# Feed-forward products taken as five float32r matmuls in place of two float32 ones, with the turns of z and h moved behind the down product

### What does this kernel compute?

```python
# y is the causal attention's projected output, added to its input
h = rmsnorm(y, g2)
t2 = x_mid + y + gelu(h @ w1.T) @ w2.T          # w1: 768 x 192
z = layernorm(t2)                               # 8192 x 192
sig = sigmoid(z @ Wg.T)                         # 32 experts
topk_idx = top_k(sig + e_bias, 6)               # slots and gates of the experts follow from it
shared = (silu(z @ Wsg) * (z @ Wsu)) @ Wsd      # Wsg, Wsu: 192 x 928
out = t2 + shared                               # the expert phase adds the routed part
```

### Which lines change?

Every activation and weight of the four products with K = 192 is split into a high piece (rounded to float32r) and a low piece (what is left, as float32r). The pieces are stacked to 128 rows, so that high x high, low x high and high x low of the 192 channels fill five float32r matmuls per product. The turns read 128 columns each, so that the second bank holds channels 64 to 191. Per turned tile ScalarE writes three high copies and VectorE two subtractions. The turn of z of half n comes in the same half, behind the down product, and the turn of the next h behind the slot sums. The weights are loaded in six stacked pieces each into space of `hidden` and `inter`, and are split once on ScalarE and VectorE.

```diff
+F32R = mybir.dt.float32r
...
+    GROUPS = 3
+    PARTS = 5
+    HALF = P // 2
+    TERMS = ((0, 0), (1, 0), (2, 1), (3, 1), (4, 2))
...
-        w1 = sb("w1", [CHUNK, CHUNKS, FFN_CHUNKS * P])
+        w1 = sb("w1", [P, PARTS, FFN_CHUNKS * P])
         w2 = sb("w2", [P, FFN_CHUNKS, C])
-        gain = sb("gain", [CHUNK, CHUNKS])
-        w_route = sb("w_route", [CHUNK, CHUNKS, EXPERTS])
+        gain = sb("gain", [P, GROUPS])
...
+        h_t = sb("h_t", [P, 4, BANK])
...
+        w1_raw = hidden[:, :, :].rearrange("p k t -> p (k t)")[:, 0:GROUPS * FFN_CHUNKS * P].rearrange("p (g f) -> p g f", g=GROUPS)
+        route_raw = hidden[:, :, :].rearrange("p k t -> p (k t)")[:, GROUPS * FFN_CHUNKS * P:GROUPS * (FFN_CHUNKS * P + EXPERTS)].rearrange("p (g f) -> p g f", g=GROUPS)
+        shared_raw = inter[:, :, :].rearrange("p k t -> p (k t)")[:, 0:GROUPS * SHARED_CHUNKS * SHARED_CHUNK].rearrange("p (g f) -> p g f", g=GROUPS)
...
+                def load_stacked(to, of, loaded, slow=False):
+                    for part, pieces in enumerate((((0, 0, 0, CHUNK), (CHUNK, 1, 0, P - CHUNK)),
+                                                   ((0, 0, 0, HALF), (HALF, 1, P - CHUNK, HALF)),
+                                                   ((0, 0, HALF, CHUNK - HALF), (CHUNK - HALF, 1, 0, CHUNK)))):
+                        for at, c, row, count in pieces:
+                            sp.dma_start(to[at:at + count, part:part + 1], of[row:row + count, c:c + 1], allow_slow_non_contiguous=slow).then_inc(loaded, 16)
...
+                load_stacked(gain[:, :], d["g2"], w1_loaded, True)
+                load_stacked(w1_raw, d["w1"], w1_loaded)
+                load_stacked(route_raw, d["w_route"], w1_loaded)
+                for to, of in ((ident[:, :], d["ident"]),):
                     sp.dma_start(to, of).then_inc(w1_loaded, 16)
+                load_stacked(shared_raw, d["w_gate"], gate_loaded)
                 for to, of in ((w2[:, :, :], d["w2"]),
-                               (w_route[:, :, :], d["w_route"]), (route_bias[:, :], d["route_bias"]),
-                               (w_gate[:, :, :], d["w_gate"]), (w_up[:, :, :], d["w_up"]), (w_down[:, :, :], d["w_down"]),
+                               (route_bias[:, :], d["route_bias"]), (w_down[:, :, :], d["w_down"]),
...
+                sp.wait_ge(high_split, 3)
+                sp.wait_ge(low_split, 3)
+                load_stacked(shared_raw, d["w_up"], up_loaded)
...
-                        tr = nc.tensor.transpose(ps_turn[0:CHUNK, c, t * P:(t + 1) * P], of[:, t, c * CHUNK:(c + 1) * CHUNK], ident[:, :])
+                        tr = nc.tensor.transpose(ps_turn[:, c, t * P:(t + 1) * P], of[:, t, c * HALF:c * HALF + P], ident[:, :])
...
-                        for c in range(CHUNKS):
-                            mm = nc.tensor.matmul(ps_big[:, k % 2, :], w1[:, c, k * P:(k + 1) * P], h_t[:, c, :], start=(c == 0), stop=(c == CHUNKS - 1))
+                        for part, side in TERMS:
+                            mm = nc.tensor.matmul(ps_big[:, k % 2, :], w1[:, part, k * P:(k + 1) * P].bitcast(F32R), h_t[:, side, :].bitcast(F32R),
+                                                  start=(part == 0), stop=(part == PARTS - 1))
...
-                        for c in range(CHUNKS):
-                            mm = nc.tensor.matmul(logits[:, t * EXPERTS:(t + 1) * EXPERTS], z_t[:, c, t * P:(t + 1) * P], w_route[:, c, :],
-                                                  start=(c == 0), stop=(c == CHUNKS - 1))
+                        for part, side in TERMS:
+                            mm = nc.tensor.matmul(logits[:, t * EXPERTS:(t + 1) * EXPERTS], z_t[:, side, t * P:(t + 1) * P].bitcast(F32R),
+                                                  w_route[:, part, :].bitcast(F32R), start=(part == 0), stop=(part == PARTS - 1))
...
-                            for c in range(CHUNKS):
-                                mm = nc.tensor.matmul(ps_big[0:SHARED_CHUNK, bank, :], weights[:, c, k * SHARED_CHUNK:(k + 1) * SHARED_CHUNK], z_t[:, c, :],
-                                                      start=(c == 0), stop=(c == CHUNKS - 1))
+                            for part, side in TERMS:
+                                mm = nc.tensor.matmul(ps_big[0:SHARED_CHUNK, bank, :], weights[:, part, k * SHARED_CHUNK:(k + 1) * SHARED_CHUNK].bitcast(F32R),
+                                                      z_t[:, side, :].bitcast(F32R), start=(part == 0), stop=(part == PARTS - 1))
...
                 y_stage(0, 0, True)
-                pe.wait_ge(w1_loaded, 16 * 3)
-                pe.wait_ge(w1_ready, CHUNKS)
+                pe.wait_ge(w1_loaded, W1_LOADS)
+                pe.wait_ge(high_split, 2)
+                pe.wait_ge(low_split, 2)
+                h_turn(0, 0)
 
                 def half(b, n, first, last):
                     opening = first and n == 0
                     if not opening:
-                        z_turn(b, n - 1)
+                        if first:
+                            pe.wait_ge(high_split, 4)
+                            pe.wait_ge(low_split, 4)
                         route_stage(b, n - 1)
-                    h_turn(b, n)
                     f1_stage(b, n, first)
                     if opening:
                         pe.wait_ge(consts_loaded, consts)
...
                     if not opening:
                         s1_stage(b, n - 1, False)
                         s2_stage(b, n - 1, False)
+                    z_turn(b, n)
+                    if not opening:
                         slot_stage(b, n - 1, first, False)
+                    if not final:
+                        h_turn(b, n + 1)
 
                 in_loop(pe, half)
...
+                def take_low(b, n, terms, turned, high, low, used, last_use):
+                    dve.wait_ge(used.sem, last_use)
+                    dve.wait_ge(turned.sem, turned.after(b, n * CHUNKS))
+                    dve.wait_ge(high.sem, high.after(b, n * 3))
+                    nc.vector.tensor_tensor(terms[0:HALF, 1, :].bitcast(F32R), ps_turn[0:HALF, 0, :], terms[0:HALF, 0, :], ALU.subtract).then_inc(low.sem, 1)
+                    dve.wait_ge(turned.sem, turned.after(b, n * CHUNKS + 1))
+                    dve.wait_ge(high.sem, high.after(b, n * 3 + 2))
+                    nc.vector.tensor_tensor(terms[:, 2, :].bitcast(F32R), ps_turn[:, 1, :], terms[:, 3, :], ALU.subtract).then_inc(low.sem, 1)
...
+                def low_of(parts, raw):
+                    nc.vector.tensor_tensor(parts[:, 1:4:2, :].bitcast(F32R), raw[:, 0:2, :], parts[:, 0:3:2, :], ALU.subtract).then_inc(low_split, 1)
...
+                dve.wait_ge(w1_ready, GROUPS)
+                dve.wait_ge(w1_loaded, W1_LOADS)
+                dve.wait_ge(high_split, 1)
+                low_of(w1, w1_raw)
+                dve.wait_ge(high_split, 2)
+                low_of(w_route, route_raw)
+                dve.wait_ge(gate_loaded, 16 * 6)
+                dve.wait_ge(high_split, 3)
+                low_of(w_gate, shared_raw)
+                h_lows(0, 0)
...
+                    if opening:
+                        dve.wait_ge(up_loaded, 16 * 6)
+                        dve.wait_ge(high_split, 4)
+                        low_of(w_up, shared_raw)
                     if not opening:
                         out_stage(b, n - 1)
+                    z_lows(b, n)
+                    if not (last and n == 1):
+                        h_lows(b, n + 1)
...
-                    nc.gpsimd.tensor_scalar(w1[:, c, :], w1[:, c, :], gain[:, c:c + 1], None, ALU.mult).then_inc(w1_ready, 1)
+                pool.wait_ge(w1_loaded, W1_LOADS)
+
+                for c in range(GROUPS):
+                    nc.gpsimd.tensor_scalar(w1_raw[:, c, :], w1_raw[:, c, :], gain[:, c:c + 1], None, ALU.mult).then_inc(w1_ready, 1)
...
+                def take_high(b, n, terms, turned, ready):
+                    act.wait_ge(turned.sem, turned.after(b, n * CHUNKS))
+                    nc.scalar.copy(terms[:, 0, :].bitcast(F32R), ps_turn[:, 0, :]).then_inc(ready.sem, 1)
+                    act.wait_ge(turned.sem, turned.after(b, n * CHUNKS + 1))
+                    nc.scalar.copy(terms[:, 3, :].bitcast(F32R), ps_turn[:, 1, :]).then_inc(ready.sem, 1)
+                    nc.scalar.copy(terms[HALF:P, 1, :].bitcast(F32R), ps_turn[HALF:P, 1, :]).then_inc(ready.sem, 1)
+
+                def high_of(parts, raw):
+                    nc.scalar.copy(parts[:, 0:5:2, :].bitcast(F32R), raw).then_inc(high_split, 1)
...
+                high_of(w1, w1_raw)
+                high_of(w_route, route_raw)
+                act.wait_ge(gate_loaded, 16 * 6)
+                high_of(w_gate, shared_raw)
                 scale_h(0, 0)
+                copy_h_t(0, 0)
...
                 def half(b, n, first, last):
                     opening = first and n == 0
                     if not opening:
-                        copy_z_t(b, n - 1)
                         take_score(b, n - 1)
```

(110 more changed lines are left out.)

### What did one profiled run look like?

One profiled execution on the slowest core, in us unless ns is written; L12 is line 12 of the kernel. 1 busy time (PEld: TensorE's weight loads), 2 busy tenths in 40 slices (PEclk: granted clock), 3 DMA queues, 4 the chain that ended last, 5 costly groups with the idle time before them and its releaser, 6 DMA issues. The chain is left out here.

```text
span 5119.8 us, 94796 instructions
## 1 busy us (share of the span) xinstructions
PE 4473.5 (87%) x28016; PEld 2746.0 (54%) x28016; DVE 3292.6 (64%) x6576; ACT 2724.5 (53%) x4193; POOL 2099.8 (41%) x1240
## 2 busy tenths in 40 slices
PE   7746999999999999478798999999799999999798
PEld 3323555555555555355444454444455556655587
DVE  8758999999999999465688888888322232222100
ACT  2224888888888887254677777777322222221000
POOL 6538999999999999443100000000100000000121
PEclk9977999999999999698899999999799999999655
DMA  4542222222222211387311111111211011100342
GB/s 141 172 153 71 79 66 75 65 76 69 76 72 68 75 46 55 83 251 227 83 41 46 44 41 46 44 41 48 75 32 32 19 32 29 32 22 14 104 130 55
DMA packets 437127, 375.47 MB, mean 73 GB/s; under 512 B 228867, under 2 KB 340253, under 8 KB 437050
## 3 DMA queue, kind: packets, MB, share of 16 engines
q1 hardware_dynamic: 430362, 358.13, 24.9%
q0 software_dynamic: 6688, 16.41, 1.3%
HBM read 232.54 MB, written 142.34 MB: 73 GB/s over the span
## 5 line engine op out<-in xcount | busy, mean ns | idle before, releaser
L334 DVE CUSTOM_DVE_ANT_0 first_negated<-first_ps_scores,first_masks 128x1024 f32<-128x1024 f32 x768 | 923.3, 1221 | 178.5 <-PE first_ps_scores L247 115.4
L386 ACT ACTIVATE first_probs<-first_negated,first_row_min 128x1024 f32<-128x1024 f32 x768 | 866.0, 1156 | 220.9 <-DVE first_row_min L334 205.5
L259 PE MATMUL first_ps_probs_t<-first_ident,first_probs 128*128 128x128 f32 x6144 | 834.3, 277 | 110.1 <-DVE first_probs_t L343 58.9
L259 PEld LDWEIGHTS first_ps_probs_t<-first_ident,first_probs 128*128 128x128 f32 x6144 | 711.5, 142 | 331.7 <-ACT first_probs L386 119.6
L897 POOL TENSOR_TENSOR lepe_total<-lepe_total,lepe_product 96x1024 f32<-96x1024 f32 x360 | 865.8, 2405 | 2.1
L887 POOL TENSOR_TENSOR lepe_product<-lepe_image,lepe_weights 96x1024 f32<-96x1024 f32 x360 | 699.4, 1944 | 25.9
L334 DVE CUSTOM_DVE_ANT_0 second_negated<-second_ps_scores,second_masks 128x128 f32<-128x128 f32 (+7 forms) x768 | 568.0, 754 | 192.6 <-PE second_ps_scores L247 169.2
L386 ACT ACTIVATE second_probs<-second_negated,second_row_min 128x128 f32<-128x128 f32 (+7 forms) x768 | 590.4, 778 | 120.6 <-DVE second_row_min L334 106.8
L259 PE MATMUL second_ps_probs_t<-second_ident,second_probs 128*128 128x128 f32 x3456 | 523.4, 279 | 63.2 <-ACT second_probs L386 62.9
L247 PE MATMUL first_ps_scores<-first_keys,first_queries 96*128 96x512 bf16 x1536 | 465.7, 385 | 77.0 <-DMA first_keys<-split_k 59.7
L395 ACT COPY first_probs_t<-first_ps_probs_t 128x512 f32<-128x512 f32 x768 | 414.1, 591 | 175.3 <-PE first_ps_probs_t L259 171.9
(11 more groups left out here) (185 smaller groups left out, 6147.3 us busy)
## 6 DMA issues: line engine op xcount, KB each, us to landing
first_masks<-mask SPq DMA_DIRECT2D x96, 512.0 KB, 7.2
pf_w_in<-w_gate_up SPq DMA_DIRECT2D x32, 696.0 KB
split_k<-pa_parts SPq DMA_DIRECT2D x96, 192.0 KB
first_queries<-split_q SPq DMA_DIRECT2D x96, 192.0 KB, 2.7
first_keys<-split_k SPq DMA_DIRECT2D x96, 192.0 KB, 2.7
split_k<-pc_parts SPq DMA_DIRECT2D x96, 192.0 KB, 2.9
second_queries<-split_q SPq DMA_DIRECT2D x96, 192.0 KB
second_keys<-split_k SPq DMA_DIRECT2D x96, 192.0 KB
```

The lines of the kernel that those rows point to most:

```text
L259: tr = nc.tensor.transpose(ps_probs_t[:, h % RING, (b - first) * P:(b - first + 1) * P], probs[:, i % 2, b * P:(b + 1) * P], ident[:, :])
L334: nc.vector.tensor_tensor_reduce(negated[:, i % 2, 0:wide], ps_scores[:, i % 2, 0:wide], added, -1.0, 3.0e38, ALU.add, ALU.min, row_min[:, ...
L386: nc.scalar.activation(probs[:, i % 2, 0:wide], negated[:, i % 2, 0:wide], ACT.Exp, bias=row_min[:, i % items:i % items + 1], scale=-1.0). ...
```

### How fast was the old version?

| | value |
|---|---|
| time, median of 3 runs | 5130.78 us (5116.36 to 5134.85) |
| the profiled execution | 5122.08 us, span 5119.8 us |
| PE busy | 4473.5 us (87%), 28016 matmul records |
| PEld busy (weight loads) | 2746.0 us (54%) |
| DVE, ACT, POOL busy | 64%, 53%, 41% |
| feed-forward phase in the trace | first DMA issue at 3621.24 us, last gate product at 4759.7 us |
| PE, ACT and DVE busy of the stretch 4198 to 4266 us (one half) | 65.18, 17.28 and 18.33 us of 68.00 |

### What happened to the run time?

Faster: a run takes 4.1% less time than it did.

The changed kernel takes 4917.38 us (median of 3 runs, 4914.99 to 4917.6) against 5130.78 us before: a ratio of 0.9589, 95% interval 0.956 to 0.9619. The forecast was 4940 us in a range of 4890 to 5020.

A forecast was written before the change was run, and what follows sets the result against it. The prediction took TensorE to bound the feed-forward phase: 225 us off for cheaper products, 17 us back for routing and activation chains, 17 us for the opening, -191 us in sum, so about 4940 us, range 4890 to 5020.

The forecast's parts named there:

- TensorE sets the pace: Feed-forward phase: TensorE's records follow each other without idle time except at the handoff between halves; a product takes 1.72 us.
- A float32r matmul of 512 columns as cheap as a bfloat16 one: First-layer, gate and up products: about 0.22 us per matmul, 1.08 us per product instead of 1.72, 225 us less.
- The rival: Same products: a float32r matmul occupies the array for 0.43 us, five cost 2.15 us, about 5300 us; slower given 0.11.
- The milder rival: Same products: weight loads of 128 rows not hidden, half of the gain left, about 5020 us; no chance of its own.
- The chains of gelu and silu behind the products: Behind the products: chains of about 0.9 us stand close to a product's 1.08 us, costing +0.6 us per half.
- The handoff counted as even: Slot sums to first layer, 6.5 us: hiding waits of 0.85 and 0.72 us is used up by copies and subtractions.
- The opening, +17 us: Once, before the first product: GpSimd's w1 scaling 4.39 to 6.6 us, splits and some twenty more DMA issues, about 17 us.
- The sum: Whole kernel: -225 + 17 + 17 = -191 us, so about 4940 us.
- handoff with the routing: Between halves: handoff even, routing from 16 records to 20 matmuls at 0.12 us each, +0.5 us.

### Why the forecast of the time held, and which steps of it did not

The main cause of the measured outcome, a ratio of 0.9589, is that a product of the first, gate and up layers takes 1.16 us of TensorE instead of 1.72. The second cause is the new order: the moved turns take away idle time between the halves, which also had cost TensorE's clock. With the new order alone and float32 products the kernel took 5045.03 us, 81 us under the 5126.4 us that the kernel before took beside it; with the new products alone in the old order it took 5009.74 us, 117 us under. Both together brought 213 us in the measured medians, 15 more than the sum of the parts. By the profiled length of the phase the parts are 71 and 115 us and both together 211.5, 26 more. So 15 to 26 us come only from the combination: the new order is worth 71 us without the splits of the operands and 96 us with them, as it also hides the splits.

By stages of the profile, from before to after, the 211.5 us are: gate and up products 138 (462.4 to 324.3 us in the sum of 16 halves), first layer about 67 (12.72 to 8.55 us per half), handoff about 13 (7.05 to 6.21 us), down products of both layers 3, less 9 at the opening.

- **TensorE sets the pace, and a product's array time is the lever: right.** With a sixth matmul in each product the kernel took 4993.49 us, 76 us more, where 352 products times 0.231 us are 81. It holds in one direction only: with four matmuls it took 4873.1 us, 44 less. With four, the bank of the up products (fill, VectorE's multiplication, fill again) takes 2.05 us, against 1.85 us of matmuls. One reading was too wide: TensorE is not without idle time outside the handoff, as it also waits 0.9 us for VectorE's last product ahead of each down product. It does so in both kernels, so nothing of the gain hangs on it.
- **A float32r matmul of 512 columns as cheap as a bfloat16 one, 0.22 us: right in kind, too low in size.** It was 0.231 us, so a product is 1.16 us and not 1.08, 27 us less gain in 352 products. A float32 record took 0.429 us, and a float32 matmul leaves two of them. The Trainium skill, page "FP8 and Floating Point Precision", section "TensorE Precision Notes", states that true FP32 makes four passes through the array and a reduced-precision FP32 exists that reads four bytes and truncates to FP22. The trace agrees on the first: two records of 0.429 us are four times 512 columns at 2.4 GHz, which is 0.213 us per pass. That float32r is the second format, at one pass, is inferred here: its 0.231 us per matmul are near the length of one such pass, and no run looks at the format itself.
- **The rival, a float32r matmul at the price of a float32 record, 0.43 us and 5300 us in all: did not come about.** The milder rival, weight loads of 128 rows that are not hidden and take half of the gain, did not come about either: at most 0.018 us per matmul (0.231 less 0.213) could be that, 32 us in 1760 matmuls. No run tells what the 0.018 us are.
- **The chains of gelu and silu behind the products, +0.6 us per half: right in size as far as the trace shows, but not by the chain that was meant.** The gate and up stage gained 8.6 us per half, where 16 products at the measured price give 16 x (1.717 - 1.155) = 9.0. In 6 of the 16 halves ScalarE loads silu's table for 1.28 us only when the first gate product is there, TensorE waits 0.89 us for that silu, and the stage takes 20.9 instead of 19.7 us; before, the longer product hid half of that (29.1 against 28.5). In the first layer TensorE's matmuls waited 3.8 us in all for gelu, 0.24 us per half, up to 1.2 us where two table loads of 1.28 us stand ahead of the first gelu. With the 0.4 us lost in the gate and up stage that is 0.6. It is a lower bound: where the clock was full throughout, the first layer took 7.5 to 8.6 us, and six products at the measured price are 6.9. What stood open was mostly the loading of tables, which the forecast did not name, and not the pace of the activations.
- **The handoff counted as even, with the order worth nothing: the step that failed.** The forecast weighed two waits of 0.85 and 0.72 us against the new copies and subtractions, and took the sum as zero. It did not price the order by itself, and it left the clock out. (The copies it counted at 0.53 us took 0.58 each, and the waits averaged 0.8 and 1.0 us.) The order alone made the handoff 2.5 us per half shorter (7.05 to 4.55), and the first layer, with the same 24 records, 2.1 us shorter (12.72 to 10.63). Before, the granted clock was 0.50 in the first 4 us of the first layer in 11 of 14 halves; with the same matmuls in the new order and no wait in the handoff it was 1.00 in all 14. With the new products in the old order the waits were 2.24 and 2.29 us, the handoff 11.7 us, and the clock was down at the start of all 14 first layers. The rows on which the forecast rested showed it: 24 records at 0.43 us are 10.3 us, and the row of the first layer said 13.83.
- **Where the order's gain went in the changed kernel.** The splits take most of it back: three high copies and two subtractions per tile leave waits of 0.48 us in some halves and 0.69 in the others, the routing is longer (20 matmuls in 2.3 us instead of 16 in 1.7), the clock is down in three of the 14 handoffs, and the handoff is 6.21 us and not 4.55. So the handoff was even within 0.8 us, as the forecast had it, but as the sum of two large terms.
- **The opening, +17 us: half of that.** It grew by 8.6 us, from 23.6 to 32.2. GpSimd's scaling came out as forecast (6.57 us), and VectorE's splits ran beside ScalarE's and beside the turn of h.
- **The sum: near, in part by luck.** The forecast gave 191 us, the phase gained 211.5. By stages, forecast against measured: gate and up products 154 and 138 (16 too much), first layer 61 and 67 (the products' price gives 54, the rest is clock won back, less the waits for gelu), handoff with the routing a loss of 8 and a gain of 13 (21 too little), down products 0 and 3, opening a loss of 17 and of 9. The total held because an oversized product term met a clock that was left out, an undersized handoff and an overcharged opening; the split of the gain between products and order was off by much more, as the order's 71 to 81 us show.

On the clock, the Trainium skill, page "TensorE: Matmul & The Clock Gate", section "A second HAM failure mode: psum-queue depth-cycling", states that short idle times of TensorE between groups of matmuls can be frequent enough to make the clock go down and up. The kernel before agrees: with two waits of 0.7 to 1.7 us in each handoff the clock was down in 11 of 14 halves. What makes it fall in one half and not in another is not shown: before, it stayed up in 3 halves with the same waits as in others where it fell, and the changed kernel waits 0.6 us per handoff, and its clock is down in 8 of 14 halves.

### What carries over to other kernels?

Divide a stage's length by its count of matmuls before taking a price from one record: here 13.8 us for work of 10.3 said that the stage ran at half clock for a part of its time. The new order, which ended that and the waits ahead of it, gained 71 to 81 us with the arithmetic unchanged, against 115 to 117 us for the new arithmetic in the old order. When products get cheaper, the preparation of their operands grows in weight, and moving it behind other matmuls is part of the price: without the move nearly half of the gain is lost. And look at what loop stands behind the shorter product; here one matmul less per product brought little over half of its array time. The same holds for what a longer product had covered: the table loads on ScalarE were there before, and TensorE waits longer for them now that its products are shorter.

### What did the runs show of the hardware?

- Float32r matmuls of 128 rows and 512 columns started 0.231 us apart at the full clock; a float32 one leaves two records 0.429 us apart. The Trainium skill, page "TensorE: Matmul & The Clock Gate", section "Wait — 56ns, not 53.3ns?", states that back-to-back matmuls at the full clock start N / 2.4 GHz plus about 2.5 ns apart. That agrees for float32 (1024 cycles are 426.7 ns, measured 429.2) and not for float32r (213.3 ns, measured 231, 18 ns more), where the measurement decides.
- Writing the low piece from PSUM took VectorE as long for 64 rows as for 128: 683 ns against 691. ScalarE's casts to float32r took 0.58 to 0.59 us for 512 columns, whether 64 rows or 128; its float32 copies of 96 rows before took 0.58.
